# Attention on TensorE in one tile shape, with the products of each key block in another order

**Profile.** How to read it: one execution, slowest core, us unless ns; L and a number is a source line. 1 busy time by engine, 2 the same in 40 slices (tenths; PEclk the granted TensorE clock), 3 DMA queues, 4 the chain that set the end, 5 groups by cost and what they waited for, 6 DMA issues and landing times.

```text
span 1320.0 us, 20058 instructions
## 1 busy us (share of the span) xinstructions
PE 1169.5 (89%) x7584; PEld 349.5 (26%) x7584; DVE 666.5 (50%) x1176; ACT 1134.5 (86%) x1386; POOL 104.8 (8%) x98
## 2 busy tenths in 40 slices
PE   0998979999999999999999999999999999868794
PEld 0544412212122212121221222221212212336563
DVE  6663434444444444444444444444444444597988
ACT  3564489999999999999999999999999998647572
POOL 2233310000000000000000000000000000010113
PEclk9998989999999999999999999999999999989898
DMA  5123211111111101111111111101101100000003
GB/s 185 50 76 97 64 41 29 29 30 37 36 35 32 29 28 29 29 29 29 30 38 36 36 31 28 29 29 29 29 28 31 37 20 8 0 5 1 0 17 112
DMA packets 37287, 49.09 MB, mean 37 GB/s; under 512 B 8775, under 2 KB 27079, under 8 KB 37191
## 3 DMA queue, kind: packets, MB, share of 16 engines
q1 hardware_dynamic: 37191, 47.81, 12.6%
HBM read 30.87 MB, written 12.58 MB: 33 GB/s over the span
## 4 chain that ended last, share of the span: by engine, by line
ACT 38%; issue 29%; PE 17%; DVE 13%; POOL 1%; SPq 1%; DMA 1%; ACTq 0%; DVEq 0%; POOLq 0%
ACT work L544 35%; PE ps L1227 5%; PE ps L1215 4%; PE ps L1109 3%; PE ps L1116 3%; DVE stats L652 3%; DVE work L1003 1%; DVE v_sb L964 1%; DVE y_sb L964 1%; DVE y_sb L696 1%; DVE v_sb L881 1%; DMA k_parts<-parts 1%; PE ps L1136 1%; POOL k_two L337 1%; PE ps L1172 0%
## 5 line engine op out<-in xcount | busy, mean ns | idle before, releaser
L544 ACT ACTIVATE work<-ps 128x1024 f32<-128x1024 f32 x1024 | 960.5, 1023 | 24.8 <-PE ps L1215 22.3
L1227 PE MATMUL ps<-work,v_head 128*32 128x512 f32 x4096 | 547.3, 606 | 0.1
L788 DVE TENSOR_REDUCE group_max<-ps 128x2 f32<-128x1024 f32 x248 | 304.1, 1226 | 216.6 <-PE ps L1150 216.6
L1215 PE MATMUL ps<-q_two,k_two 64*128 64x512 f16 x1408 | 273.4, 389 | 43.3 <-ACT work L544 33.8
L1215 PEld LDWEIGHTS ps<-q_two,k_two 64*128 64x128 f16 x1408 | 67.6, 93 | 441.2 <-ACT work L544 403.4
L890 DVE STREAM_TRANSPOSE square<-ps 128x512 f32<-128x512 f32 x32 | 22.9, 717 | 247.3 <-PE ps L1227 247.3
L1215 PE MATMUL ps<-parts 64*128 64x512 f16 x640 | 123.9, 386 | 14.8 <-ACT work L544 12.0
L1227 PEld LDWEIGHTS ps<-work,v_head 128*32 128x32 f32 x4096 | 80.7, 108 | 119.1 <-issue 118.0
L350 POOL TENSOR_TENSOR v_head<-v_sb,one_col 128x256 f32<-128x256 f32 x32 | 19.6, 614 | 887.5 <-PE ps L1227 887.5
L1215 PEld LDWEIGHTS ps<-parts 64*128 64x128 f16 x640 | 30.9, 92 | 196.7 <-ACT work L544 181.5
L1150 PE MATMUL ps<-group_sums,q_two 63*128 63x512 f16 x352 | 70.6, 379 | 7.0 <-DMA q_two<-q_parts 5.2
(11 more groups left out here) (144 smaller groups left out, 836.8 us busy)
## 6 DMA issues: line engine op xcount, KB each, us to landing
k_two<-k_parts SPq DMA_DIRECT2D x44, 128.0 KB
x_sb<-in_x SPq DMA_DIRECT2D x8, 512.0 KB, 7.9
y_sb<-square SPq DMA_DIRECT2D x128, 32.0 KB, 2.4
out<-y_sb SPq DMA_DIRECT2D x8, 512.0 KB, 2.9
q_parts<-parts SPq DMA_DIRECT2D x16, 240.0 KB, 2.4
k_parts<-parts SPq DMA_DIRECT2D x16, 240.0 KB, 2.4
k_two<-k_parts SPq DMA_DIRECT2D x44, 64.0 KB
q_two<-q_parts SPq DMA_DIRECT2D x44, 64.0 KB
```

Source lines behind the costliest of these rows:

```text
L544: nc.scalar.activation(probs[:, (m * KB + kb) % RING, half * 2 * CT:(half + 1) * 2 * CT].rearrange("p (a q) -> p a q", a=2), ps[:, half * ...
L788: nc.vector.tensor_reduce(group_max[:, m % 2, j:j + CB + 1:CB], ps[:, 4:6, :], AX_X, ALU.max).then_inc(s_gmax, 1)
L1215: last = nc.tensor.matmul(ps[:, half * 2 + n, :], kT[m % 3][rows, kb * P:(kb + 1) * P], qT[m % 3][rows, half * CT:(half + 1) * CT], start= ...
L1227: last = nc.tensor.matmul(ps[c * VW:(c + 1) * VW, 6 + m % 2, :], v_head[:, m % 2, kb, :], probs[:, (m * KB + kb) % RING, c * CT:(c + 1) * ...
```

**Old kernel.**

| what | value |
|---|---|
| time, median of 3 runs | 1323.84 us (1322.32 to 1324.8) |
| the profiled execution: its time, its span | 1321.74 us, 1320.0 us |
| TensorE (PE) busy | 1169.5 us, 89% |
| ScalarE (ACT) busy | 1134.5 us, 86% |
| VectorE (DVE) busy | 666.5 us, 50% |
| exponentials (L544) | 1024, 960.5 us busy |
| value product (L1227) | 4096 matmuls, 547.3 us busy |
| scores (L1215), both groups | 2048 matmuls, 397.3 us busy |
| VectorE's transpose of a bank (L890) | 32, mean 717 ns |

**Reference program.**

```python
q = proj_h(v @ Wq.T)
k = proj_h(v @ Wk.T)
vv = jnp.transpose((v @ Wv.T).reshape(B, T, h, dh), (0, 2, 1, 3))
sc = (-jnp.einsum('bhqi,bhki->bhqk', q[..., :1], k[..., :1]) + jnp.einsum('bhqc,bhkc->bhqk', q[..., 1:], k[..., 1:])) / dh ** 0.5
at = jax.nn.softmax(sc, axis=-1)
out = jnp.einsum('bhqk,bhkc->bhqc', at, vv)
```

**Modification.** All products of the attention's blocks use tiles of 64 rows by 32 columns: a score or group matmul is cut into four column tiles, the value product into two row halves that sum into a bank of their own each (6 and 7), which VectorE adds after the transposes. The order of a block becomes: second score pair, value product of two blocks ago, first score pair, group pair. The value products of a head now use both banks, so block 2 has none and block 3 has two. Group pairs start in block 4 instead of 3.

```diff
+QUARTERS = P // 32
-G_FIRST = 3
+G_FIRST = 4
+        o_other = square[:, 3, :]
@@ divide
-                nc.vector.transpose(o_turned, ps[:, 6 + m % 2, :]).then_inc(s_turned, 1)
+                nc.vector.transpose(o_turned, ps[:, 6, :])
+                nc.vector.transpose(o_other, ps[:, 7, :]).then_inc(s_turned, 1)
                 dve.wait_ge(s_turned, g + 1)
+                nc.vector.tensor_tensor(o_tokens[:, :, 0:DH + 1], o_tokens[:, :, 0:DH + 1],
+                                        o_other.rearrange("p (j i) -> p j i", i=VW)[:, :, 0:DH + 1],
+                                        ALU.add).then_inc(s_summed, 1)
+                dve.wait_ge(s_summed, g + 1)
@@ group_product
-                return nc.tensor.matmul(ps[:, bank, :], qT[m % 3][rows, q0:q0 + P], group_sums[rows, :],
-                                        start=True, stop=True)
+                for c in range(QUARTERS):
+                    last = nc.tensor.matmul(ps[c * VW:(c + 1) * VW, bank, :],
+                                            qT[m % 3][rows, q0 + c * VW:q0 + (c + 1) * VW], group_sums[rows, :],
+                                            start=True, stop=True)
+                return last
@@ scores
-                    last = nc.tensor.matmul(ps[:, half * 2 + n, :], kT[m % 3][rows, kb * P:(kb + 1) * P],
-                                            qT[m % 3][rows, half * CT:(half + 1) * CT], start=True, stop=True)
+                    for c in range(QUARTERS):
+                        k0 = kb * P + c * VW
+                        last = nc.tensor.matmul(ps[c * VW:(c + 1) * VW, half * 2 + n, :], kT[m % 3][rows, k0:k0 + VW],
+                                                qT[m % 3][rows, half * CT:(half + 1) * CT], start=True, stop=True)
@@ weigh
-                    after(pe, s_turned, g - 1)
-
-                for c in range(QC):
-                    last = nc.tensor.matmul(ps[c * VW:(c + 1) * VW, 6 + m % 2, :], v_head[:, m % 2, kb, :],
-                                            probs[:, (m * KB + kb) % RING, c * CT:(c + 1) * CT], start=(kb == 0), stop=(kb == KB - 1))
+                    after(pe, s_turned, g)
+
+                for n in range(2):
+                    rows = slice(n * HALF, (n + 1) * HALF)
+                    for c in range(QC):
+                        last = nc.tensor.matmul(ps[c * VW:(c + 1) * VW, 6 + n, :], v_head[rows, m % 2, kb, :],
+                                                probs[rows, (m * KB + kb) % RING, c * CT:(c + 1) * CT],
+                                                start=(kb == 0), stop=(kb == KB - 1))
@@ head
-                    if G_FIRST <= kb < G_FIRST + PAIRS and not last:
-                        group_scores(g + 1, m + 1, kb - G_FIRST)
+                    if kb > 2:
+                        weigh(g, m, kb - 2 - (kb == 3))
+                    elif kb < 2 and not first:
+                        weigh(g - 1, m - 1, KB - 2 + kb)
                     if kb + 1 < KB:
                         scores(g, m, kb + 1, 0)
                     elif not last:
                         scores(g + 1, m + 1, 0, 0)
-                    if kb > 0:
-                        weigh(g, m, kb - 1)
-                    elif not first:
-                        weigh(g - 1, m - 1, KB - 1)
+                    if G_FIRST <= kb < G_FIRST + PAIRS and not last:
+                        group_scores(g + 1, m + 1, kb - G_FIRST)
+                    if kb == 3:
+                        weigh(g, m, 1)
+                    if kb == KB - 1 and last:
+                        weigh(g, m, KB - 2)
```

More of the change, by code:

```diff
@@ L175, in sandwich @@
         s_shift = [sem(f"s_shift{n}") for n in range(2)]
-        s_scores, s_exp, s_pv, s_turned, s_rden, s_divided, s_out = map(
-            sem, ("s_scores", "s_exp", "s_pv", "s_turned", "s_rden", "s_divided", "s_out"))
+        s_scores, s_exp, s_pv, s_summed, s_turned, s_rden, s_divided, s_out = map(
+            sem, ("s_scores", "s_exp", "s_pv", "s_summed", "s_turned", "s_rden", "s_divided", "s_out"))
         s_dims = [sem(f"s_dims{n}") for n in range(2)]
```

**Effect.** New time over old: 0.9836, so faster.

The changed kernel takes 1300.95 us (median of 4 runs, 1300.73 to 1303.68), beside 1323.08 us for the kernel before (median of 4): a ratio of 0.9836, 95% interval 0.9819 to 0.9854. That is 22 us less.

The account below looks back on a forecast made before the run. It took attention to be bound by ScalarE's exponentials, held back by TensorE close behind. Saving 0.84 us in each of 31 heads, 26 us, less 2 at the end, gave 1324 - 24 = 1300 us, 1292 to 1325 in 8 of 10 cases.

Parts of the forecast that it names:

- A head's exponentials could start 0.916 us apart instead of 0.945: Attention on ScalarE: with free score banks exponentials start 0.916 us apart, so a head takes 29.3 us, not 30.24.
- 29.4 had been forecast: Attention, time per head in us after the change, set against 30.24 before, in each of 31 heads.
- three pairs at 0.22 us and a value product at 0.87: TensorE, block with a group pair: removing tile shape changes makes it 1.53 us where it was 1.83.
- the small matmuls and loads hidden: TensorE: added small matmuls and weight loads expected hidden; 8 loads before the change need 0.16 us together.
- The feared 0.40 us per pair: TensorE rival: eight small matmuls stream worse, 0.40 us per pair, head 31.2 us, kernel about 1353; chance of slower 0.16.
- a group block costs TensorE 1.83 us: TensorE, block with a group pair: 1.83 us equals two exponentials at the free pace, so every late release costs time.
- each score pair is ready long before its exponential: Attention block order: claimed for score pairs once the value product stands behind the second scores; no separate size given.
- About 2 us at the end: End of the kernel: later last value product, with a 0.72 us bank transpose and an addition on VectorE, costs about 2 us.
- the 0.84 counted for it: Attention: saving per head in us, 30.24 - 29.4, in each of 31 heads, 26 us.
- the saving was forecast at 24 us: Whole kernel: 26 us saved over 31 heads, less 2 us at the end.
- the 1324 from which the saving was taken off: Whole kernel: starting time in us used in the forecast, 1324 - 24 = 1300.

**Why the prediction was right.**

The forecast was 1300 us (1292 to 1325) and faster; measured were 1300.95 us against 1323.08.

**The main cause.** Before, the pace of ScalarE's exponentials, which fill most of the span, was set by a path through two engines: an exponential ends, the pair of scores that it releases runs, then the value product, then the other pair, and only then can that pair's exponential start. From the first exponential's start to the last one's it took 2.82 us, for three steps that ScalarE alone takes in 2.75. In this path stood two changes of tile shape of TensorE, 64x128 to 128x32 and back. One shape throughout cut the distance from pair to pair around a value product from 1.32 to 1.08 us, the path fell to 2.59 us, under ScalarE's own pace, and the stalls of 0.08 to 0.10 us in every other block went. TensorE's total time was not the limit, since blocks without a group pair, in which it stood idle, stalled as much. Three runs show that the path was. With the new shapes in the old order (one value product per head moved up, so that its ring slot came free in time) the kernel took 1304.8 us, 19 less than before. With old shapes and old order, and the value product merely cut by a quarter of its columns, so that the same distance fell to 1.10 us, it took 1299.3 us. And with only the score and group products of the changed kernel put back into 64x128 tiles the distance was 1.34 us and the kernel took 1347.3. The new order has a smaller part: alone, in the old shapes, it gave 8.6 us where each block kept one value product.

Step by step:

- *A head's exponentials could start 0.916 us apart instead of 0.945, and TensorE kept them from it.* Right: in a stream without stalls they start 0.903 to 0.921 us apart. A head fell from 30.24 to 29.53 us, where 29.4 had been forecast.
- *The distances: three pairs at 0.22 us and a value product at 0.87, 1.53 us per block with a group pair; the small matmuls and loads hidden.* Right: 0.22 and 0.86 were measured, together 1.52. Eight small matmuls took the time of two large ones, and sixteen weight loads 0.33 us beside the running scores. The feared 0.40 us per pair didn't come.
- *That a group block costs TensorE 1.83 us, just two exponentials, so that every late release costs time.* This was misread. Of the 1.83 us 0.07 were a wait for ScalarE: the first scores stood 0.29 us behind the group pair, not for a change of tile shape, since both use 64x128, but because the exponential that frees their banks ended only 0.05 before they began. The products themselves need 0.22 + 0.22 + 0.32 + 1.00 = 1.76. And the time of three pairs and a value product isn't what bound. Blocks without a group pair, in which TensorE stood idle, stalled as much, and the new order with the old shapes and one value product per block kept pairs of blocks at 3.74 us. What bound is the path around the value product, which the group pair isn't part of.
- *With the value product behind the second scores, each score pair is ready long before its exponential.* This step failed. The order only swaps which pair stands behind the value product: alone, with one value product in every block, it brought 8.6 us (1315.4), mostly at the turn of the maxima, a transpose on TensorE once a head that no longer stands between the value product and the scores, and left the stalls of every other block as they were. Even in the changed kernel the pair behind a value product ends only 0.10 us before its exponential starts.
- *The doubled value product of block 3 had no term in the sum.* It costs 0.3 us per head here, in block 4, and so takes back most of what the turn of the maxima gives. In the old shapes it is far dearer: 1339.2 us with it and 1315.4 without, 24 us. That is why the order with the doubling, alone, made the kernel slower by 16 us, and why it pays only with the shapes. With the new shapes it depends on the order in turn: with both value products of block 3 at its end, the kernel took 1327.6 us, because ScalarE waited for a slot of its ring; with the first of the two behind the second scores, 1304.8.
- *About 2 us at the end for the later value product, the second transpose and the addition.* Right: from the start of the last exponential to the end of the span it was 159.4 us before and 161.2 after, 1.7 more. The last head itself, though, fell by 1.95 us instead of the 0.84 counted for it.

That the forecast came out to 1 us is in part luck. All delays had been taken off at once, by ScalarE's own pace, without knowing which of them were the path's and which the turn's. At that pace a head takes 32 x 0.917 = 29.3 us; 29.4 was forecast, the 0.1 without a reason. The doubling's 0.3 us and 0.09 us in block 0 had no term, but half of them came back: after a stall ScalarE's next starts follow at 0.903 instead of 0.917 us, and a head ended only 0.2 above 29.3. So the saving was forecast at 24 us and measured at 22 (20.6 between the two profiled spans), and the kernel before took 1323.1 in place of the 1324 from which the saving was taken off.

**What to carry to other kernels.**

Two engines that are both near 90% busy need not be short of time: look for the path that goes from one to the other and back, add up its pieces with record ends and releases, and set it against the faster pace seen in a stretch without waits. On TensorE, products of different tile shapes that alternate in such a path cost time at each change (here 0.10 and 0.14 us); cutting all to one shape can pay although the kernel here then had 19360 matmuls instead of 7584. A change of order should be tried with and without what it drags along (here a block with two value products): alone it can look like a loss and still be a gain, or the other way round.

**What the hardware showed that was not expected.**

- **A change of tile shape costs some 0.10 us going into the f32 value product and 0.14 to 0.16 coming out.** From pair to value product 0.32 us against 0.22, from value product to pair 1.00 (out of 128x32) and 1.02 (out of 64x32) against 0.86. The weights of the next shape were not loaded before the new matmuls started, 0.32 us behind the start of the scores and after 0.23 us in which no weights were loaded, while in one shape they load 0.02 us behind the start of the scores. The Trainium skill (TensorEngine Tiling (Array Packing), Key Properties) states that a change of the tiling mode drains the engine; the trace agrees, with these numbers.
- **Matmuls in different small tiles start 3 to 4 ns apart.** In the changed kernel the eight score matmuls that start at 634.77 us have all started within 23 ns. The Trainium skill (TensorE: Matmul & The Clock Gate, The mechanism) gives about 4 ns from tile to tile; the trace agrees.
- **The length of ScalarE's record is no measure of its pace.** After a stall a record of the same exponential lasts 1.02 us and the next starts follow at 0.903 us, each record 0.013 longer than the last; once it has reached 1.14 us (in the changed kernel) it stays, and starts are 0.917 apart. In both the ends are 0.917 apart. A stall of 0.07 us shows in no gap of the timeline, since records overlap by more than that; it shows in the distances of starts alone.
